# Early loads on one queue, layer-norm statistics in pairs of tiles, warm-up products in four groups, new engine orders

## What was changed

All 13 early loads (4 of x, 9 of weights) are issued by SyncE in one queue, in the order in which they are used; before, ScalarE issued five of them. AG and RS work on pairs of tiles, so that the first two tiles can be normalised while the next two are still in the statistics. The statistics of the second chunk keep their place behind the flag (FR). The warm-up products go from two groups (14, 4) to four (12, 3, 4, 4): the second waits for the second piece of x, the third for the aggregation of the second pair. The constant fill of `v_aug` waits for nothing now. The costs in `plan()` are adjusted, and the queues of all engines are ordered anew; of these only the beginnings are shown.

```diff
@@ -36,9 +36,10 @@
 PROBS = 4
 BANKS = 8
 PREFIX = (4, 3)
+X_LANDS = (3900.0, 4900.0)
 BY_TANH = (False, False, True, True, False)
 PIECES = 3
-WARMING = (14, 4)
+WARMING = (12, 3, 4, 4)
 
 NCH, NT, NG, KC, MH = 2, 8, 4, 2, 6
 LATE = ((0, 4), (4, 6), (6, 8))
@@ -96,8 +98,7 @@
 
 
 WEIGHTS = tuple((n, j) for j in range(PIECES) for n in range(2)) + tuple((2, j) for j in range(PIECES))
-FETCH = {("x", 0): "LW", ("x", 1): "LW", **{key: "LA" if n % 2 else "LW" for n, key in enumerate(WEIGHTS)},
-         ("x", 2): "LA", ("x", 3): "LW"}
+FETCH = {key: "LW" for key in (("x", 0), ("x", 1), *WEIGHTS, ("x", 2), ("x", 3))}
 
 
 def packed(strips, way=1):
@@ -161,47 +162,47 @@
 ORDER = {
     "tensor": (
-        "WU XT*4 WU G U G U G U FS G BR U G*2 U*2 D*2 XT D*5 XT D*5 G*3 U*2 G*2 XT*2 U QK U*2 G U RR*2 D*2 "
+        "WU*2 XT*2 WU XT*2 WU G*2 U*2 G*2 U FS BR U G U XT G U D*2 XT D*6 G D*4 G U*2 G U G XT*2 G QK G U*3 "
 ...
     "scalar": (
-        "LA*6 HW*2 XC*4 HW*6 SI*3 HH SI HH SI*2 HH*2 HW XC HH*2 XC SI*3 HH*2 XC*2 Q0 SI Q2 HH SI HH SI RW "
+        "LA XC HW XC*3 HW*5 SI HW SI*2 HH SI HH HW HH HW HH SI XC SI XC HH*2 SI*3 HH*2 XC*2 SI Q0 SI Q2 SI "
 ...
     "vector": (
-        "WM ID ST*4 AG XW*2 NO*4 XW XL*4 XW*6 FA FR ST*4 AG HM*2 NO HM NO*2 HM NO HM*2 XL FOLD XL RE ST RE "
+        "WM ST*2 AG ST*2 NO AG NO XW NO*2 XL XW XL*3 XW*7 FA FR ST*2 AG ST*2 NO AG NO HM NO*2 HM*3 ID HM XL "
 ...
     "gpsimd": (
-        "RS*2 FILL HL*6 TR RS HL*2 PK Q3 HL*2 LOW HL*2 RS MP*2 Q3 MP*6 RS MP*2 HL*3 MP HL MP RS HL*2 RS HL*6"
+        "TR RS*4 HL*6 FILL RS*2 PK HL LOW HL Q3 HL*4 RS*2 MP*2 Q3 MP*5 RS MP RS MP*3 HL*3 RS MP HL*6 RS HL*3"
     ),
     "sync": (
-        "LW*10 SV*6 LD*8 OUT*5"
+        "LW*15 SV*6 LD*8 OUT*5"
     ),
@@ -341,19 +344,18 @@
         return [(FETCH["x", TILES[norm][0] // PAIR + i // PAIR], "x", TILES[norm][0] // PAIR + i // PAIR)] if norm < 2 else [
                 ("RE", norm - 2, i // PAIR, 0) if norm < 4 else ("WR", norm - 4, i // PAIR)]
 
-    issued, fetched = {"scalar": 2040.0, "sync": 740.0}, 0
+    issued, landed = 740.0, [*X_LANDS] + [
+        7300.0 + 900.0 * n for n in range(len(FETCH) - 2)]
     add("scalar", ("LA", "table"), 1300)
-    for key, by in FETCH.items():
-        engine = "scalar" if by == "LA" else "sync"
-        issued[engine] += 475.0
-        fetched += 4 * P * CHUNK
-        add(engine, (by, *key), 475, lag=2500.0 + fetched / 265.0 - issued[engine])
+    for key, at in zip(FETCH, landed):
+        issued += 475.0
+        add("sync", (FETCH[key], *key), 475, lag=at - issued)
     add("sync", ("LW", "small"), 10300, lag=5000)
     add("sync", ("LW", "masks"), 3600, after=[("TR",)], lag=3000)
     add("vector", ("WM",), 1100)
     for n, count in enumerate(WARMING):
-        add("tensor", ("WU", n), 213 * count, after=[("XT", 0, KC - 1, TURNS[0] - 1)] if n else [("WM",)],
-            banks=0 if n else 1, frees=[(("WU", 0), None)] if n else [], lag=0.0)
+        add("tensor", ("WU", n), 213 * count, after=[[("WM",)], [("LW", "x", 1)], [("AG", 0, 1)],
+            [("XT", 0, KC - 1, TURNS[0] - 1)]][n], banks=0 if n else 1, frees=[(("WU", 0), None)] if n == 3 else [], lag=0.0)
     for key in WEIGHTS:
         loaded = [(FETCH[key], *key)]
         add("scalar", ("HW", *key), 600, after=loaded + [("LA", "table")])
@@ -364,7 +366,7 @@
     add("tensor", ("BR",), 1100 + 0.25 * sum(PREFIX) * (1.68 * CHUNK + 58), after=[("FR",)] +
         [(kind, 0, m) for kind, n in zip("GU", PREFIX) for m in range(n)])
     add("gpsimd", ("LOW",), 1200, after=[("FR",), ("FILL",)])
-    add("gpsimd", ("FILL",), 1900, after=[("NO", 0, TPC - 1)])
+    add("gpsimd", ("FILL",), 1850)
     add("vector", ("ID",), 500)
     add("gpsimd", ("PK",), 3400, after=[("FILL",)])
     add("gpsimd", ("TR",), 4000)
@@ -374,17 +376,18 @@
         q = ffn_of(l)
         tiles = cols_of(l) // P
         for i in range(tiles):
-            add("vector", ("ST", l, i), 340, after=x_ready(l, i) + [("FR",) for _ in range(l == 1)])
-        add("vector", ("AG", l), 40 + 68 * tiles, after=[("ST", l, tiles - 1)])
-        add("gpsimd", ("RS", l), 300 + 255 * tiles, after=[("AG", l)])
+            add("vector", ("ST", l, i), 340, after=x_ready(l, i))
+        for h in range(tiles // 2):
+            add("vector", ("AG", l, h), 176, after=[("ST", l, 2 * h + 1)])
+            add("gpsimd", ("RS", l, h), 930, after=[("AG", l, h)])
         for i in range(tiles):
             add("vector", ("NO", l, i), 323,
-                after=[("RS", l)] + [("XT", l - 2, k, TURNS[l - 2] - 1) for k in range(KC) if l >= 2])
+                after=[("RS", l, i // 2)] + [("XT", l - 2, k, TURNS[l - 2] - 1) for k in range(KC) if l >= 2])
         for s in range(TURNS[l]):
             lo, hi = turn(l, s)
             cols = (hi - lo) * P
             for k in range(KC):
-                add("tensor", ("XT", l, k, s), 120 * (hi - lo), after=[("NO", l, hi - 1)], banks=1)
+                add("tensor", ("XT", l, k, s), 128 * (hi - lo), after=[("NO", l, hi - 1)], banks=1)
                 copied = [(("XT", l, k, s), None)]
                 add("scalar", ("XC", l, k, s), 64 + 0.84 * cols, after=[("XT", l, k, s), ("LA", "table")] +
                     ([("U", q - 2, MH - 1)] if q is not None and q >= 2 else []), frees=copied if q is None else [])
@@ -818,13 +821,13 @@
             for kind, *k in order["gpsimd"]:
                 if kind == "RS":
 
-                    l, = k
-                    pool.wait_ge(mv_done, l + 1)
-                    n = cols_of(l) // P
-                    nc.gpsimd.tensor_tensor(var_eps[:, l % 2, 0:n], mv[:, l % 2, 0:n, 1], eps[:, 0:n],
+                    l, h = k
+                    n, two = V0[l] + h + 1, slice(2 * h, 2 * h + 2)
+                    pool.wait_ge(mv_done, n)
+                    nc.gpsimd.tensor_tensor(var_eps[:, l % 2, two], mv[:, l % 2, two, 1], eps[:, 0:2],
                                             ALU.add).then_inc(vareps_done, 1)
-                    pool.wait_ge(vareps_done, l + 1)
-                    nc.gpsimd.tensor_tensor(rstd[:, l % 2, 0:n], var_eps[:, l % 2, 0:n], neg_half[:, 0:n],
+                    pool.wait_ge(vareps_done, n)
+                    nc.gpsimd.tensor_tensor(rstd[:, l % 2, two], var_eps[:, l % 2, two], neg_half[:, 0:2],
                                             ALU.pow).then_inc(rstd_done, 1)
                 elif kind == "LOW":
 
@@ -842,7 +845,6 @@
                     pool.wait_ge(staging_free, 1)
                 elif kind == "FILL":
 
-                    pool.wait_ge(xn_done, TPC)
                     nc.gpsimd.memset(v_aug[:, :, :, HD:2 * HD], 1.0).then_inc(v_ones_set, 1)
                 elif kind == "TR":
 
@@ -929,8 +931,6 @@
 
                     act.wait_ge(consts_done, 5)
                     nc.scalar.activation(warm[:, :], eps[:, :], ACT.Silu)
-                elif kind == "LA":
-                    fetch(act, *k)
                 elif kind == "HW":
 
                     n, j = k
@@ -1086,17 +1086,17 @@
                     wait_for_x(dve, l, i)
                     nc.vector.bn_stats(stats[:, l % 2, i, :], x[:, TILES[l][0] + i, :]).then_inc(stats_done, 1)
                 elif kind == "AG":
-                    l, = k
-                    dve.wait_ge(stats_done, X0[l + 1])
+                    l, h = k
+                    dve.wait_ge(stats_done, X0[l] + 2 * h + 2)
                     if l >= 2:
                         dve.wait_ge(xn_done, X0[l - 1])
-                    for i in range(cols_of(l) // P):
+                    for i in range(2 * h, 2 * h + 2):
                         last = nc.vector.bn_aggr(mv[:, l % 2, i, :], stats[:, l % 2, i, :])
                     last.then_inc(mv_done, 1)
                 elif kind == "NO":
 
                     l, i = k
-                    dve.wait_ge(rstd_done, l + 1)
+                    dve.wait_ge(rstd_done, V0[l] + i // 2 + 1)
                     if l >= 2:
                         dve.wait_ge(xt_done, XT0[l - 1])
                     nc.vector.tensor_scalar(xn[l % 2][:, i, :], x[:, TILES[l][0] + i, :],
@@ -1302,7 +1302,8 @@
                 elif kind == "WU":
 
                     n, = k
-                    pe.wait_ge(warming_set, 1)
+                    if n < 3:
+                        pe.wait_ge(*((warming_set, 1), (loaded["x", 1], 16), (mv_done, 2))[n])
                     for _ in range(WARMING[n]):
                         nc.tensor.matmul(bank(("WU", 0)), warming[:, 0:P], warming[:, :], start=True, stop=True)
                 elif kind == "FS":
```

More of the change, by code:

```diff
@@ L64 @@
 X0 = sums_before([hi - lo for lo, hi in TILES])
+V0 = sums_before([(hi - lo) // 2 for lo, hi in TILES])
 PAIR = 2
@@ L256, in run @@
                         did = True
+                        if engine == "vector":
+                            break
             first = at["tensor"]
@@ L420, in plan @@
             for h in range(HALVES[q]):
-                add("tensor", ("D", q, m, h), 475,
```

(5 more changed lines are left out.)

## What the kernel has to compute

```python
# x (8, 1024, 256) f32; 16 heads; ffn weights int, scaled by 1/127
def _L0_attn_ref(x, wq, wk, wv, wo, head_dirs, scale):
    ...
    q_on_dir = jnp.einsum('bhtd,hd->bht', q3, head_dirs)
    k_on_dir = jnp.einsum('bhtd,hd->bht', k3, head_dirs)
    dot_scores = jnp.einsum('bhtd,bhsd->bhts', q3, k3) * scale
    geo_bias = q_on_dir[..., :, None] * k_on_dir[..., None, :]
    scores = jnp.where(causal, dot_scores + geo_bias, -jnp.inf)
    attn = jax.nn.softmax(scores, axis=-1)
    ...
    return out @ wo
def _L0_ffn_ref(x, w_gate, w_up, w_down):
    gate = jnp.einsum('bsd,hd->bsh', x, wg)
    up = jnp.einsum('bsd,hd->bsh', x, wu)
    h = jax.nn.silu(gate) * up
    return jnp.einsum('bsh,dh->bsd', h, wd)
x = x + 0.5 * _L0_ffn_ref(_layernorm(x), ...)
x = x + _L0_attn_ref(_layernorm(x), ...)
x = x + 0.5 * _L0_ffn_ref(_layernorm(x), ...)
```

## The kernel as it stood

| what | value |
|---|---|
| time, median of 3 (lowest, highest) | 214.96 us (213.97, 217.03) |
| profiled execution: its own time, span of its slowest core | 213.02 us, 211.2 us |
| spans of cores 0 to 7 | 207.6, 209.0, 207.6, 211.2, 210.6, 211.0, 207.7, 207.0 us |
| mean granted clock, cores 0 to 7 | 0.992, 0.992, 0.992, 0.965, 0.972, 0.973, 0.992, 0.992 |
| busy: PE, DVE, ACT, POOL | 95%, 81%, 66%, 28% |
| share of the chain that ended last: PE, DVE, DMA, issue | 81%, 9%, 3%, 3% |
| landing of the 256 KB early loads, median from issue: x, gate, up, down (SyncE's) | 3.5, 8.2, 8.0, 11.0 us |

### One profiled run, no edit

One profiled execution on the slowest core, in us unless ns is written; L12 is line 12 of the kernel. 1 busy time (PEld: TensorE's weight loads), 2 busy tenths in 40 slices (PEclk: granted clock), 3 DMA queues, 4 the chain that ended last, 5 costly groups with the idle time before them and its releaser, 6 DMA issues.

```text
span 211.2 us, 6293 instructions; the slowest of 8 cores (207.0 to 211.2 us)
## 1 busy us (share of the span) xinstructions
PE 200.1 (95%) x2448; PEld 136.6 (65%) x2448; DVE 170.1 (81%) x397; ACT 138.9 (66%) x292; POOL 58.6 (28%) x118
## 2 busy tenths in 40 slices
PE   7299999989999999999999999999999999999992
PEld 2076888757957665554475555565665566799992
DVE  4396999636999998699999999999999953257672
ACT  2270853356038695788977998879988899633840
POOL 2200998479240301101101030101702114024500
PEclk9859999999999996799999999999999999999998
DMA  5982000100000152200000000000000000000113
GB/s 147 294 280 67 0 5 0 40 2 5 0 3 0 46 140 86 94 14 3 3 0 3 2 5 3 3 0 3 3 0 3 0 5 5 0 3 0 53 50 106
DMA packets 6342, 7.78 MB, mean 37 GB/s; under 512 B 1768, under 2 KB 3912, under 8 KB 6312
## 3 DMA queue, kind: packets, MB, share of 16 engines
q1 hardware_dynamic: 5592, 6.04, 9.3%
q10 hardware_dynamic: 720, 1.31, 2.3%
HBM read 5.10 MB, written 2.04 MB: 34 GB/s over the span
## 4 chain that ended last, share of the span: by engine, by line
PE 81%; DVE 9%; DMA 3%; issue 3%; ACT 1%; SPq 0%; DVEq 0%
PE banks L1220 24%; PE banks L1429 16%; PE banks L1383 12%; PE banks L1332 11%; PE banks L1252 6%; DVE xn L1102 4%; PE banks L1440 4%; DMA w_f<-w_gate 3%; PE banks L1299 3%; DVE maxima_own L1170 2%; PE banks L1406 2%; PE banks L1355 1%; PE banks L1394 1%; PE banks L1414 1%; PE banks L1397 1%
## 5 line engine op out<-in xcount | busy, mean ns | idle before, releaser
L1013 ACT ACTIVATE probs<-banks 128x512 f32<-128x512 f32 (+1 forms) x160 | 79.8, 568 | 10.6 <-PE banks L1252 6.9
L1170 DVE TENSOR_REDUCE maxima<-banks 128x1 f32<-128x512 f32 (+3 forms) x128 | 66.7, 580 | 4.2 <-PE banks L1252 3.9
L1220 PE MATMUL banks<-x_hi,w_hi 128*128 128x512 f32 (+1 forms) x120 | 42.4, 373 | 0.0
L1220 PE MATMUL banks<-x_lo,w_hi 128*128 128x512 f32 (+1 forms) x120 | 39.5, 351 | 0.4 <-issue 0.4
L1429 PE MATMUL banks<-probs,v_aug 128*32 128x256 f32 (+3 forms) x576 | 39.7, 395 | 0.0
L1383 PE MATMUL banks<-q_rows,k_rows 30*128 30x256 bf16 (+3 forms) x288 | 36.6, 277 | 0.0
L1383 PE MATMUL banks<-k_rows,q_rows 30*128 30x512 bf16 (+3 forms) x192 | 35.5, 336 | 0.0
L893 POOL TENSOR_TENSOR h_lo<-h_sb,h_hi 128x512 fp32r<-128x512 f32 (+1 forms) x24 | 27.6, 1162 | 20.6 <-ACT h_hi L970 20.5
L1252 PE MATMUL banks<-edges,steps 32*128 32x32 bf16 (+1 forms) x704 | 29.1, 182 | 0.0
L1170 DVE TENSOR_REDUCE maxima_own<-banks 128x1 f32<-128x256 f32 (+2 forms) x64 | 26.8, 482 | 0.0
L1252 PEld LDWEIGHTS banks<-edges,steps 32*128 32x128 bf16 x704 | 23.5, 94 | 5.0 <-issue 0.9
(11 more groups left out here) (98 smaller groups left out, 255.5 us busy)
## 6 DMA issues: line engine op xcount, KB each, us to landing
rows_dram<-qk_parts SPq DMA_DIRECT2D x6, 144.0 KB, 2.5
x<-x_in SPq DMA_DIRECT2D x3, 256.0 KB, 3.5
w_f<-w_up ACTq DMA_DIRECT2D x3, 256.0 KB, 8.0
w_f<-w_gate SPq DMA_DIRECT2D x3, 256.0 KB, 8.2
out<-x SPq DMA_DIRECT2D x3, 256.0 KB, 2.1
w_f<-w_down SPq DMA_DIRECT2D x2, 256.0 KB, 11.0
q_rows<-rows_dram SPq DMA_DIRECT2D x4, 128.0 KB
k_rows<-rows_dram SPq DMA_DIRECT2D x4, 128.0 KB
```

What stands on the lines that cost most here:

```text
L1013: nc.scalar.activation(probs[:, unit % PROBS, j, 0:n], bank(("S", a, u, j))[:, 0:n], ACT.Exp).then_inc(exp_done, 1)
L1170: last = nc.vector.tensor_reduce(to, bank(("MX", a, u, j))[:, o:o + n], AX_X, ALU.max)
L1220: op = nc.tensor.matmul(to, stationary, moving, start=(first and k == 0), stop=(last and k == len(ops) - 1))
```

## Timing with the edit

The edit saved 2.6% of the run time.

The changed kernel takes 208.33 us (median of 5 runs, 208.05 to 211.14) against 214.96 us before (median of 5, 213.97 to 217.03); the ratio is 0.9744, 95% interval 0.9699 to 0.9788.

A forecast was written before the change was run, and what follows sets the result against it. TensorE, 95% busy after the first microseconds, was taken to set the end by when its real products start and how dense they run. Earlier start 4.2 + warm-up 0.4 - costs 0.3 = 4.3 us gain: 210.6 us, range 207.3 to 213.8.

The forecast's parts named there:

- The start was to come 4.2 us earlier: Kernel head: statistics going pair by pair into normalisation start the first product, before at 13.86 us, some 4.2 us earlier.
- The last pair was put at 7.5 us: Kernel head: last pair of tiles normalised by about 7.5 us, then transposed and split by about 9.5.
- The loads were to hold this up little: Early loads: 2.88 MB at about 290 GB/s take 9.9 us; last weight piece lands near 13 to 14.5 us.
- ScalarE no longer helping to issue: Load issue at the start: counted with more instructions for the pairs as a cost of 0.3 us at most.
- the flag would come 3.5 to 4 us earlier: Flag that opens the branch, before at 19.29 us: last weight piece checked by about 15.2, flag some 3.5 to 4 earlier.
- The gain was to pass to the end: After the head: later work is the same in amount and TensorE-bound, so the 4.3 us gain reaches the end.
- The new order was priced at nothing, with 2 us either way: Reordered engine queues: no gain or loss counted, with an uncertainty of 2 us either way.
- The strongest way to no gain: Score stage: new order meets low clock; two more slices cost 4.2 us, leaving about 215 us, not faster.

## Afterwards

### Why the prediction was right or wrong

The main cause of the measured outcome is the granted clock. In the kernel before, some cores of every execution drop from 2.4 to 1.2 GHz for some 7 us near 80 us, in the score stage (the q times k products and their masks), and the slowest core sets the time. A core reading is one core's span and mean clock in one run: 83 of 152 had a mean clock below 0.985 and a median span of 211.6 us, the rest 207.8 us. With the changed kernel none of 40 had, and the slowest core's median span fell from 212.7 to 206.3 us. Of these 6.4 us, 2.2 are the gain of an undisturbed core (207.8 to 205.6). The other 4.2 come with the low clock: 3.4 of them, by estimate, are what 6.8 us at half speed cost; for the remaining 0.8 no run has a cause by itself (some of the slowest cores of the kernel before are also at half clock for longer at the start).

That the new orders behind the flag keep the low clock away was tried from both sides. With the new start of the kernel (loads, statistics, warm-up) but the old orders behind it, 9 of 10 runs still had such a core, 19 of 80 readings, and the kernel took 212.53 us in the median of all ten; the slowest core had 210.5 us there and 206.3 with the new orders, again 4.2 us. With the new orders behind a late start, none of the eight cores profiled fell in the score stage, and none of 80 readings was below 0.98 (211.93 us). And when in the changed kernel one product, that of q and k, was moved so that 6.1 us of scores stood together, all eight cores profiled fell in them or at their end, and the kernel took 213.57 us with the early start in place; at most 3.4 of the 5.1 us that its median core lost are the clock, the rest is waiting that the move brought.

**The direction and the total.** 210.6 us was forecast in a range of 207.3 to 213.8, and 208.33 was measured. That the total came near is luck in part: the early start brought about 2 us less than its 4.3 (2.2 us on the slowest core, 212.7 to 210.5), and the new orders, priced at nothing with 2 us either way, brought 4.2.

**The start was to come 4.2 us earlier.** This term was mis-sized: the first product came 1.8 us earlier in the median of the cores (13.3 to 11.4 us). Two steps of the estimate failed. The last pair was put at 7.5 us. It was normalised from 8.6 us where x landed early, because GpSimd builds the mask constants first, up to 5.9 us, so that no first deviation is ready before 6.9, and the aggregation of the second pair stands behind the first normalisation in VectorE's queue; on core 3, whose second piece of x landed at 6.9, it was 9.34. And the estimate was made against one of the later cores, at 13.86. Putting GpSimd's masks behind the deviations gained nothing (210.19 us): the first normalisation came at 5.74 us on one core, but the second pair took 1.50 in place of 0.73 us beside GpSimd's writes.

**The loads were to hold this up little, and ScalarE no longer helping to issue was counted as a part of 0.3 us of cost.** The landing was forecast well (13 to 14.5 us for the last weight piece; 13.5 to 15.9 measured, median 13.8), the worth of the single queue was not. With the loads alone back on two queues the kernel took 210.71 us. The last weight pieces land later then, at 16.4 us in the median, the checks of VectorE wait for them, and the flag comes at 17.3 to 19.2 in place of 16.6 to 18.5 us. The median core loses 2.1 us, part of it to a low clock in the first 24 us. That the flag would come 3.5 to 4 us earlier was too much; it was 1.6 in the median. In the changed kernel the checks are done about 1 us ahead of the flag, and on all eight cores it comes 5.2 us behind the first product: it waits for TensorE's products, so it could move no further than they did.

**The gain was to pass to the end.** It did in the main. With the new start and the old orders the first product came 1.7 us earlier, the flag 2.1 and the end of an undisturbed core 1.4 (207.8 to 206.4).

**The new order was priced at nothing, with 2 us either way.** This is the step that failed most. On undisturbed cores it is worth about 0.8 us (206.4 with the new start and the old orders, 205.6 with both), and on the slowest core 4.2, most of it low clock that stays away. The profile before had said so much: three cores at 0.965 to 0.973 with spans of 210.6 to 211.2 us, the other five at 0.992 with 207.0 to 209.0, and slices at 0.6 and 0.7 on the page. The low clock was named, but only as something that a new order could bring, not as something it could end.

**The strongest way to no gain** was more low clock in the score stage. It did not come with this change, yet it is real: with the q and k product moved as told above, the kernel took 213.57 us, no faster than before.

**What stays open** is which trait of an order brings the fall. The longest stretch with 30- and 32-row products alone was 2.5 us in the changed kernel (no core fell), 2.98 in the one before (about half of the readings low), 3.7 to 4.3 in the one before with a v product moved (all 32 at 0.973 or less, 221.68 us) and 5.8 to 6.1 with one product of the change moved (all eight cores profiled). But with a v product moved one core kept its clock through 3.91 us and fell at the end of 3.3 us that came later; and two full products in the middle of the old stretch, which left 1.92 us of it, did not help (216.81 us, 15 to 17 of 32 readings still low). So the length of one unbroken stretch puts four of the five kernels in order and explains neither the fifth nor every core; nor is it shown why one core falls and another, with the same products 1.4 us earlier, does not. The new orders also differ from the old in much else, which no run separates. The Trainium skill, in "TensorE: Matmul & The Clock Gate", section "What's actually happening", says that a gate sets TensorE's clock by how busy it has been recently. The trace agrees as far as the two levels go (0.50 and 1.00), but here the clock fell while the profile showed the engine as busy in 2.00 of 2.00 us, with small products.

The four warm-up groups were not tried by themselves. All that can be said is that in the profiled executions the head of the kernel before ran at half clock for 3.4 or 6.8 us on every core, between 8 and 16 us, and that of the changed one at full clock on seven of eight.

### What to carry to other kernels

Before a change is priced on several cores, sort the cores by span and granted clock: where the slowest ones differ from the others by the clock alone, the first question is what brings the low clock, and only the gain of the undisturbed cores can be read off the busy times. Small products that use a fraction of the array count as busy in a profile, and here the clock fell in the midst of them; check the clock of every core after each reordering. That large products spread among them hold the clock is not shown: of two edits to the old order that were meant to do so, both cost time (216.81 us with two products put in, 221.68 us with one moved).

### What the hardware showed that was not expected

- TensorE's clock halved with the engine 100% busy, in the same instruction stream that ran through at full clock on a neighbouring core. The busy share does not show it; the granted clock does, and the time of the same eight products (1.50 us in place of 0.85).
- VectorE's normalisation (SBUF to SBUF, 128x256) takes twice as long and more while GpSimd writes constants: 1.50 us for two in place of 0.73, 2.76 for four in place of 1.37, and in the kernel before 1.60 for a single one beside the fill of `v_aug` (1.81 us), where one alone takes 0.40. The Trainium skill, "GPSIMD Engine Reference", section "1. Specifications", says that GpSimd shares its SBUF interfaces with VectorE and that the two contend when VectorE's instruction is in a 2-port mode or has two SBUF inputs. These runs agree as far as VectorE's instruction is held up; whether the normalisation is in such a mode they do not show.
- Moving five of 13 loads of 256 KB to a second queue brought the last weight piece later, at 16.4 in place of 13.8 us in the median of the cores, though the bytes stayed the same and each queue kept their order; the median core took 2 us longer.
